# First attention of a four-layer block: 72-row matmuls for the minus-maximum term, and values of four heads at once for a first key tile

## The chip, the cores and the metric

One NeuronCore of one Trainium2 chip runs the whole kernel. The metric is the device time of one execution in microseconds (us). A comparison gives the time of both kernels on the same chip.

## The reference, cut to what matters

Eight sublayers run one after the other on x of 4 x 256 tokens with 128 features. The change lies in the first one, a causal attention of 16 heads with 8 features each:

```
q = relu(ln(x) @ Wq + bq); k = relu(ctx @ Wk + bk); v = relu(ctx @ Wv + bv)
scores = einsum('bqhd,bkhd->bhqk', qh, kh) / sqrt(8)
scores = where(causal, scores, -2**32 + 1)
out = einsum('bhqk,bkhd->bqhd', softmax(scores), vh)
x = x + tanh(g) * layer_norm(out + q, gamma, beta)
```

The other sublayers (a top-2 mixture of experts, a similarity attention, a ternary-weight mixture, an attention, an fp4 network, a divergence attention and a top-1 mixture) are untouched.

## The kernel before, in words

The 1024 tokens are worked on as two halves u = 0 and u = 1 of 512 tokens (two sequences of 256 each, so four tiles of 128). Each half has its own four PSUM banks. Every engine runs one program, cut into phases by `yield`, and a string of digits and letters, `ORDER` (L83), says for all engines in which order the phases of half 0, half 1 and two extra tasks ("t": the ternary weights, "f": the fp4 weights, both VectorE work) follow one another. TensorE executes its instructions strictly in that order.

The first attention splits q and k into three bf16 parts each and lays the nine products of parts side by side, so that one bf16 matmul with a contraction of 72 rows (`SPLIT` = 9 x 8) gives the full-precision score of one head. The parts go to HBM and come back per chunk of four heads (`load_chunk`, L410, on the SP queue). Four heads are a chunk c; there are four chunks for each half.

`slots0` (L60) lays out the 56 slots of a half, in which the chunks overlap:

- `scan` (six for each chunk, `att_scan`, L762): scores with queries on the partitions. Slots i = 0 and 3 take four heads with 128 keys each, the others two heads with 256 keys each; one matmul with `ident_b` as weights adds the causal mask. VectorE takes the row maximum (L1564).
- `top` (`att_top`, L774): VectorE splits minus the maximum into three bf16 parts (L1569 to L1572), TensorE turns them, and ScalarE copies 12 rows (3 parts x 4 heads) of 512 queries into `tops(u)` (L1248), a 128 x 512 bf16 view of `big2`.
- `weigh` (six for each chunk, `att_weigh`, L781): scores again, with keys on the partitions. For each head one 72-row matmul gives the scores (L790), and one 12-row matmul, `pick` against `tops(u)`, adds minus the maximum (L791); `pick` holds ones in the rows of that head and zeros elsewhere in its 128 partitions. Then one matmul adds the mask (L792). g = i % 3 is 0 or 1 for two heads with 256 queries each (the first key tile), and 2 for four heads with 128 queries each (the second key tile). ScalarE takes the exponential of the bank into `exps(u, n)`, one of four buffers (L1254).
- `att_values` (L794), two slots behind its `weigh`: the fp32 product of the exponentials with the values and a column of ones, 9 output columns for each head, at column group 32h of the array, so that head h writes PSUM partitions 32h to 32h + 8. The slots g = 0 and 1 each issue two heads with 256 queries; the slot g = 2 issues four heads with 128 queries. Each of these fp32 matmuls stands as two instructions in the trace. Each call adds 1 to the semaphore `pv`; ScalarE waits for it before it reuses a buffer (L1253) and before it copies the sums (L1256).
- `out` (`att_out`, L810): four transposes of the summed values, which wait for ScalarE's copy (L1257), and VectorE divides (L1577, L1579).

A slot k uses bank k % 3 of its half and waits until the reader of slot k - 3 is done (`chunk_free`, L751).

While half 1 is in its last two chunks, half 0 starts the next sublayer (`l0_ffn`): transposes of the normalised x, router, ranks, places of the tokens on VectorE, eight indirect DMAs on GpSimd that scatter the tokens (L642), and a load of the sorted tokens (L489) that TensorE transposes at L889.

GpSimd sets up constants at the start (L579 to L616): the semaphore `const`, which TensorE waits for with 12 before its first instruction (L745), gets its last increment at L610; after it three `affine_select` fill `pick`.

Of the kernel before, what the change touches and what calls it, by code (L numbers as in the profile page):

```python
# [16 lines left out]
P = 128  # L17
# [3 lines left out]
HEADS, HD = 16, 8  # L21
# [33 lines left out]
HC4 = 4  # L55
CHUNKS = HEADS // HC4
SPLIT = 9 * HD
# [33 lines left out]
def build(nc, a, out):  # L91
# [6 lines left out]
    with ExitStack() as ctx:  # L98
# [3 lines left out]
        def sem(name):  # L102
            return ctx.enter_context(nc.semaphore(name))
# [97 lines left out]
        values0 = FCw[:, :].rearrange("p (t h e) -> p t h e", t=NT, h=HEADS)  # L201
# [19 lines left out]
        def S(what):  # L221
            if what not in sems:
                sems[what] = sem("s_" + what)
            return sems[what]
# [7 lines left out]
        def tok(t, u):  # L232

            return HT * u + t
# [12 lines left out]
        def bank(u, i):  # L247

            return ps[:, 4 * u + i, :]
# [14 lines left out]
        def need(eng, name, u):  # L264
            by, n = number[name]
            eng.wait_ge(S(f"{by}_made{u}"), n)
# [43 lines left out]
        def q_chunk(u, c):  # L310

            return qm[:, u, 2 * (c % 2):2 * (c % 2) + 2, :].rearrange("p a c -> p (a c)").bitcast(BF16).rearrange("p (h t) -> p h t", h=HC4)

        def k_chunk(u, c):

            return late[:, u, c % 2, :].bitcast(BF16).rearrange("p (h t) -> p h t", h=HC4)

        zeros = w14[:, 0:1, 0, :]
        pick = w14[:, 1, :, :].rearrange("p b d -> p (b d)").bitcast(BF16).rearrange("p (h k) -> p h k", h=HC4)
# [5 lines left out]
        def tops(u):  # L325

            return big2[:, u, 0:256].bitcast(BF16)
# [5 lines left out]
        def exps(u, n):  # L333

            return big[:, u, n % 4, :]
# [242 lines left out]
        def _(pool):  # L578
# [7 lines left out]
            nc.gpsimd.memset(w0d[0:P - LAST0, :, 2, :], 0.0).then_inc(S("const"), 1)  # L586
            nc.gpsimd.memset(low9[:, :, :, :], float(P)).then_inc(S("pool"), 1)
            nc.gpsimd.memset(pick, 0.0).then_inc(S("pool"), 1)
            pool.wait_ge(S("pool"), 9)
            nc.gpsimd.affine_select(out=tri_b[:, :], in_=ones_b[:, :], compare_op=ALU.is_gt, fill=0.0, base=0,  # L590
                                    pattern=[[1, P]], channel_multiplier=-1).then_inc(S("const"), 1)
            nc.gpsimd.affine_select(out=low9[:, 0, :, :], in_=low9[:, 0, :, :], compare_op=ALU.is_gt, fill=0.0, base=0,
# [20 lines left out]
            for i in range(3):  # L613
                nc.gpsimd.affine_select(out=pick, in_=pick, compare_op=ALU.not_equal, fill=1.0, base=-HC4 * i,
                                        pattern=[[-1, HC4], [0, P]], channel_multiplier=1).then_inc(S("pool"), 1)
                pool.wait_ge(S("pool"), 10 + i)  # L616
            n_pow = [0]

            def rsqrt():
# [62 lines left out]
        def _(pe):  # L682
            def mm(o, l, r, start=True, stop=True, **at):
                return nc.tensor.matmul(o, l, r, start=start, stop=stop, **at)  # L684

            def turn_weights(L, u):
                for i, groups in enumerate(prep_phases(L)):
                    if u == 0:
                        if i == 0:
                            pe.wait_ge(*{3: (S("ld_rn"), 32), 4: (S("ld_w6"), 96), 5: (S("ld_w4"), 80), 6: (S("ld_w3m"), 48)}[L])  # L690
                            need(pe, f"x{L - 1}", 0)
                            if L in (3, 5):
                                pe.wait_ge(S(f"wq{L}"), 1)
                        else:
                            pe.wait_ge(S("wt"), groups[0][0])
                        for b, (g, tiles) in enumerate(groups):
                            for k, (src, _) in enumerate(tiles):
                                r = src.shape[0]
                                last = nc.tensor.transpose(bk(0, b)[:, k, 0:r], src, ident[0:r, 0:r])
                            last.then_inc(S("wt_ps"), 1)  # L700
                    yield
# [79 lines left out]
            def att_weigh(u, k, c, i):  # L781

                if i == 0:
                    pe.wait_ge(S(f"top{u}"), c + 1)
                b, g = i // 3, i % 3
                k0 = 256 * b + P * (g // 2)
                q0, n, heads = (256 * b + P, P, range(HC4)) if g == 2 else (256 * b, 2 * P, (2 * g, 2 * g + 1))
                o = bank(u, k % 3).rearrange("p (h q) -> p h q", q=n)
                for j, h in enumerate(heads):
                    mm(o[:, j, :], k_chunk(u, c)[0:SPLIT, h, k0:k0 + P], q_chunk(u, c)[0:SPLIT, h, q0:q0 + n], j == 0, False)  # L790
                    mm(o[:, j, :], pick[0:3 * HC4, h, :], tops(u)[0:3 * HC4, q0:q0 + n], False, False)  # L791
                mm(o[:, :, 0:P], ident_b[:, :], causal_t[:, :, :].to_broadcast([P, len(heads), P]), False, True).then_inc(S(f"s_ps{u}"), 1)  # L792

            def att_values(u, c, i):  # L794

                pe.wait_ge(S(f"ex{u}"), 6 * c + i + 1)
                if i == 0:
                    if c:
                        pe.wait_ge(S(f"sum{u}"), c)
                    else:  # L800
                        need(pe, "qt", u)
                b, g = i // 3, i % 3
                t = 2 * b + g // 2
                q0, n, heads = (256 * b + P, P, range(HC4)) if g == 2 else (256 * b, 2 * P, (2 * g, 2 * g + 1))
                for j, h in enumerate(heads):
                    last = mm(bank(u, 3)[32 * h:32 * h + HD + 1, q0:q0 + n], values0[:, tok(t, u), HC4 * c + h, :],
                              exps(u, 6 * c + i)[:, n * j:n * (j + 1)], g < 2, g == 2, tile_position=(0, 32 * h))
                last.then_inc(S(f"pv{u}"), 1)

            def att_out(u, k, c):  # L810

# [5 lines left out]
            def l0_attention(L, u):  # L817
# [24 lines left out]
                for k, (what, c, i) in enumerate(SLOTS0):  # L842
                    if what == "out" and c == CHUNKS - 1:
                        att_values(u, c, 4)
                        att_values(u, c, 5)
                    chunk_free(u, k)
                    if what == "scan":
                        att_scan(u, k, c, i)
                    elif what == "top":
                        att_top(u, k, c)  # L850
                    elif what == "weigh":
                        att_weigh(u, k, c, i)
                    else:
                        att_out(u, k, c)
                    if k >= 2 and SLOTS0[k - 2][0] == "weigh" and what != "out":
                        att_values(u, *SLOTS0[k - 2][1:])
                    yield
# [264 lines left out]
            def l3_ffn(L, u):  # L1122
# [15 lines left out]
                def up(b):  # L1138
                    for g, (b0, _) in enumerate(GROUPS3):
                        if b == b0:  # L1140
                            pe.wait_ge(S(f"tx{u}"), g + 5)
                    if b < E3:
                        pe.wait_ge(S(f"ld_e3_{b}"), 32)
                    else:
                        pe.wait_ge(S(f"ov{u}_{b - E3}"), 32)
                    w = w3a[:, b, :] if b < E3 else ovw1[u][:, b - E3, :]
                    if b >= 2:
                        pe.wait_ge(S(f"h_{u}"), B0 + b - 1)
                    for j in range(4):
                        last = mm(bk(u, b % 2)[:, j, :], w[:, P * j:P * (j + 1)], tokens_t(u)[:, P * b:P * (b + 1)])  # L1150
                    last.then_inc(S(f"up_{u}"), 1)
# [871 lines left out]
```

## Time and profile before

| | us |
|---|---|
| median of three runs | 627.85 (624.0 to 631.09) |
| the profiled execution, its own time | 626.69 |
| its span | 625.0 |
| TensorE busy in the span | 493.8 (79%) |
| VectorE, ScalarE, GpSimd busy | 336.2, 211.5, 77.5 |
| mean granted TensorE clock | 0.789 |

Times inside the span count from its start. The granted clock is 0.50 or 1.00 of 2.4 GHz. PE is TensorE, PEld its weight loads, DVE VectorE, ACT ScalarE, POOL GpSimd, SP the DMA-issuing engine. In a name such as `ps<-qm,late 72*128 72x256`, PSUM is written, 72 rows by 128 columns of weights are held and 72 rows by 256 columns stream through.

### The profile page before, as it was taken

The page shows a single profiled execution, that of the slowest core. Times are in us where ns is not written, and L with a number is a line of the kernel's source. Part 1 is how long each engine was busy: PE and PEld are TensorE (multiplying, and loading weights), DVE is VectorE, ACT ScalarE, POOL GpSimd, SP SyncE. Part 2 cuts the span into 40 slices and gives each one's busy share as a digit, 9 for nine tenths or more (in the row PEclk, how much of TensorE's full clock was granted, in tenths as well). Part 3 has the DMA queues.
Part 4 walks back from the last instruction along what each step waited for, and adds up shares of the span by engine and source line. Part 5 has one row for each costly group of instructions (what it writes and reads, how often), then busy time and mean ns, then how long its engine had stood idle before and what let it go on. Part 6 is the DMA issues. An engine that isn't in the chain of part 4 may idle for free.

```text
span 625.0 us, 8428 instructions
## 1 busy us (share of the span) xinstructions
PE 493.8 (79%) x2949; PEld 351.4 (56%) x2949; DVE 336.2 (54%) x1119; ACT 211.5 (34%) x468; POOL 77.5 (12%) x104
## 2 busy tenths in 40 slices
PE   4589999999989789967779978687674664698791
PEld 2334333444437779966667866576463343577791
DVE  2744322433495635544456867668877966626111
ACT  2211212232124323313057356232631432065560
POOL 5000000000051230141310010000000001301122
PEclk9755555995556889988689999888886786588896
DMA  5796651410006056254721000000000000230632
GB/s 116 224 310 173 206 149 33 133 39 2 0 30 175 15 170 174 79 150 137 236 61 39 1 2 0 1 0 2 0 0 2 1 0 1 63 114 17 171 87 63
DMA packets 63099, 49.61 MB, mean 79 GB/s; under 512 B 5169, under 2 KB 58578, under 8 KB 63058
## 3 DMA queue, kind: packets, MB, share of 16 engines
q1 hardware_dynamic: 59890, 45.34, 25.2%
q0 software_dynamic: 1536, 3.15, 1.6%
q10 hardware_dynamic: 1632, 0.59, 0.4%
q8 instruction: 23, 0.38, 0.3%
q14 instruction: 18, 0.15, 0.1%
HBM read 36.61 MB, written 12.45 MB: 79 GB/s over the span
## 4 chain that ended last, share of the span: by engine, by line
PE 51%; DVE 23%; issue 8%; DMA 6%; POOL 5%; ACT 5%; SPq 1%; POOLq 0%; DVEq 0%
PE ps L684 46%; POOL rstd L623 2%; DVE XN L1446 2%; DVE st L1462 2%; DVE late L1441 2%; DMA big<-xs_rows 1%; DVE X L1715 1%; ACT big L1207 1%; PE ps L709 1%; DVE sc L1487 1%; DVE qm L1441 1%; PE ps L814 1%; DVE qm L1446 1%; POOL xs_rows L642 1%; DMA xs_rows<-XN,pos 1%
## 5 line engine op out<-in xcount | busy, mean ns | idle before, releaser
L623 POOL TENSOR_TENSOR rstd<-veps,neg_half 128x4 f32<-128x4 f32 x22 | 22.4, 1016 | 402.2 <-DVE veps L1445 348.8
L1564 DVE TENSOR_REDUCE sc<-ps 128x2 f32<-128x512 f32 (+1 forms) x48 | 32.6, 691 | 70.8 <-PE ps L684 70.8
L1254 ACT ACTIVATE big<-ps 128x512 f32<-128x512 f32 x48 | 28.6, 597 | 98.8 <-PE ps L684 98.8
L684 PE MATMUL ps<-qm,late 128*128 128x128 f32 (+2 forms) x224 | 54.8, 312 | 1.1 <-ACT big L1179 0.8
L684 PE MATMUL ps<-qm,w_big 128*128 128x128 f32 x344 | 46.6, 286 | 0.0
L684 PEld LDWEIGHTS ps<-qm,w_big 128*128 128x128 f32 x344 | 43.7, 202 | 0.6 <-issue 0.5
L684 PE MATMUL ps<-w2t,big 128*128 128x128 f32 x312 | 39.9, 282 | 2.0 <-ACT big L1304 1.2
L684 PEld LDWEIGHTS ps<-w2t,big 128*128 128x128 f32 x312 | 38.4, 197 | 5.1 <-ACT big L1304 2.7
L684 PE MATMUL ps<-big,FC 128*9 128x256 f32 (+2 forms) x272 | 40.5, 455 | 0.0
L684 PE MATMUL ps<-big,w 12*128 12x128 bf16 (+1 forms) x128 | 39.8, 311 | 0.0
L684 PEld LDWEIGHTS ps<-qm,late 72*128 72x128 bf16 (+1 forms) x224 | 27.2, 156 | 21.9 <-issue 12.7
L1441 DVE TENSOR_TENSOR big<-ps,big 128x384 f32<-128x384 f32 x32 | 17.6, 555 | 34.8 <-PE ps L684 34.8
L1179 ACT ACTIVATE big<-ps 128x512 f32<-128x512 f32 (+3 forms) x46 | 21.8, 497 | 40.6 <-PE ps L684 24.4
L684 PE MATMUL ps<-w_big,big 128*128 128x128 f32 x236 | 33.5, 284 | 2.2 <-ACT big L1179 1.6
L684 PEld LDWEIGHTS ps<-w_big,big 128*128 128x128 f32 x236 | 30.3, 199 | 3.1 <-ACT big L1179 2.4
L1283 ACT ACTIVATE big<-ps 128x384 f32<-128x384 f32 x32 | 15.7, 491 | 48.0 <-PE ps L684 47.8
L1304 ACT ACTIVATE big<-ps,w1s 128x512 f32<-128x512 f32 x36 | 23.2, 690 | 16.0 <-PE ps L684 16.0
L684 PE MATMUL ps<-late,qm 72*128 72x128 bf16 (+1 forms) x128 | 26.8, 333 | 1.8 <-DMA qm<-q_rows 1.8
L1715 DVE SCALAR_TENSOR_TENSOR X<-ps,cw,X 128x128 f32<-128x128 f32 x72 | 20.2, 343 | 14.0 <-PE ps L684 13.9
L1446 DVE TENSOR_SCALAR XN<-X,mv,rstd 128x128 f32<-128x128 f32 x64 | 17.8, 342 | 18.2 <-POOL rstd L623 18.2
L684 PEld LDWEIGHTS ps<-big,w 12*128 12x128 bf16 x128 | 12.3, 96 | 24.0 <-issue 16.8
L684 PE MATMUL ps<-x_parts,w1t 128*128 128x512 f32 x72 | 23.5, 441 | 1.0 <-ACT big L1304 1.0
(318 smaller groups left out, 942.2 us busy)
## 6 DMA issues: line engine op xcount, KB each, us to landing
w_big<-in_L_ffn_W SPq DMA_DIRECT2D x16, 256.0 KB, 6.6
big<-xs_rows SPq DMA_DIRECT2D x12, 256.0 KB, 3.3
ys_rows<-big SPq DMA_DIRECT2D x12, 256.0 KB, 2.5
k_rows<-big SPq DMA_DIRECT2D x6, 384.0 KB, 4.9
q_rows<-big SPq DMA_DIRECT2D x6, 384.0 KB, 5.6
late<-k_rows SPq DMA_DIRECT2D x8, 288.0 KB
qm<-q_rows SPq DMA_DIRECT2D x8, 288.0 KB
w12n<-in_L_ffn_W SPq DMA_DIRECT2D x9, 256.0 KB, 3.7
```

Of the source, the lines that this page charges most:

```text
L623: nc.gpsimd.tensor_tensor(rstd[:, k, :], veps[:, k, :], neg_half[:, :], ALU.pow).then_inc(S("rstd"), 1)
L642: nc.gpsimd.indirect_dma_start(xs_rows[u], bass.IndirectOffsetOnAxis(ap=pos[:, u, HT * k + t:HT * k + t + 1], axis=0), XN[:, tok(t, u), :] ...
L684: return nc.tensor.matmul(o, l, r, start=start, stop=stop, **at)
L1179: return nc.scalar.activation(o, i, ACT.Copy)
L1254: nc.scalar.activation(exps(u, n), bank(u, k % 3), ACT.Exp, scale=ATT).then_inc(S(f"ex{u}"), 1)
L1283: nc.scalar.activation(gated(u, b), lanes(u, b, 0), ACT.Silu).then_inc(S(f"g_{u}"), 1)
L1304: nc.scalar.activation(hidden(u, s % 4), bank(u, s % 3), ACT.Silu, scale=w1s[:, 0, s:s + 1]).then_inc(S(f"h{u}"), 1)
L1441: return nc.vector.tensor_tensor(o, x, y, op)
L1446: return nc.vector.tensor_scalar(o, x, s1, s2, op0, op1)
L1462: last = nc.vector.bn_stats(st[:, u, t, :], z[:, t, :])
L1564: last = nc.vector.tensor_reduce(to, bank(u, k % 3).rearrange("p (h k) -> p h k", h=4 if g < 0 else 2), AX, ALU.max)
L1715: last = nc.vector.scalar_tensor_tensor(out=xt, in0=bk(u, 3)[:, t, :], scalar=cw[:, tok(t, u), n:n + 1], in1=xt, op0=ALU.mult, op1=ALU.add)
```

## The change

The 12-row matmuls become 72-row matmuls, as the scores are: `pick` and `tops(u)` are both taken in their first 72 partitions. So that rows 12 to 71 of `tops(u)` hold zeros, GpSimd clears both of them at the start, ahead of the constants. And `att_values` does nothing for i = 0 and 3; for i = 1 and 4 it issues all four heads of the first key tile, 256 queries each, taking the first two heads from the exponentials of the slot before, and adds 2 to `pv`.

```diff
@@ gpsimd
             nc.gpsimd.memset(pick, 0.0).then_inc(S("pool"), 1)
-            pool.wait_ge(S("pool"), 9)
+            for u in range(2):
+                nc.gpsimd.memset(tops(u), 0.0).then_inc(S("pool"), 1)
+            pool.wait_ge(S("pool"), 11)
...
-                pool.wait_ge(S("pool"), 10 + i)
+                pool.wait_ge(S("pool"), 12 + i)
@@ att_weigh
-                    mm(o[:, j, :], pick[0:3 * HC4, h, :], tops(u)[0:3 * HC4, q0:q0 + n], False, False)
+                    mm(o[:, j, :], pick[0:SPLIT, h, :], tops(u)[0:SPLIT, q0:q0 + n], False, False)
@@ att_values
+                if i % 3 == 0:
+                    return
                 pe.wait_ge(S(f"ex{u}"), 6 * c + i + 1)
-                if i == 0:
+                if i == 1:
                     if c:
                         pe.wait_ge(S(f"sum{u}"), c)
                     else:
                         need(pe, "qt", u)
-                b, g = i // 3, i % 3
-                t = 2 * b + g // 2
-                q0, n, heads = (256 * b + P, P, range(HC4)) if g == 2 else (256 * b, 2 * P, (2 * g, 2 * g + 1))
-                for j, h in enumerate(heads):
-                    last = mm(bank(u, 3)[32 * h:32 * h + HD + 1, q0:q0 + n], values0[:, tok(t, u), HC4 * c + h, :],
-                              exps(u, 6 * c + i)[:, n * j:n * (j + 1)], g < 2, g == 2, tile_position=(0, 32 * h))
-                last.then_inc(S(f"pv{u}"), 1)
+                b, last = i // 3, i % 3 == 2
+                t, q0, n = (2 * b + 1, 256 * b + P, P) if last else (2 * b, 256 * b, 2 * P)
+                for h in range(HC4):
+                    src = exps(u, 6 * c + i)[:, P * h:P * (h + 1)] if last else exps(u, 6 * c + i - 1 + h // 2)[:, n * (h % 2):n * (h % 2 + 1)]
+                    ins = mm(bank(u, 3)[32 * h:32 * h + HD + 1, q0:q0 + n], values0[:, tok(t, u), HC4 * c + h, :], src,
+                             not last, last, tile_position=(0, 32 * h))
+                ins.then_inc(S(f"pv{u}"), 1 if last else 2)
```

## Rows read from the trace of the kernel before

**Rows 1.** The page: the chain that ended last, by engine

```profile
PE 51%; DVE 23%; issue 8%; DMA 6%; POOL 5%; ACT 5%; SPq 1%; POOLq 0%; DVEq 0%
```

**Rows 2.** Chain that ended last: start, us, what

```profile
63.78 36.33 PE ps L684 x166
```

**Rows 3.** Windows: length, PE, PEld, DVE, ACT, POOL busy, granted clock, DMA

```profile
38.28:63.57 25.29, 25.29 (x119) 10.28 (x120) 10.09 (x21) 4.65 (x8) 0.00 (x0) 0.50 0.78 217
63.57:109.00 45.43, 45.43 (x206) 16.18 (x205) 11.81 (x32) 10.02 (x17) 0.00 (x0) 0.50 0.43 123
109.00:139.90 30.90, 30.54 (x227) 14.02 (x227) 12.37 (x35) 10.02 (x18) 0.00 (x0) 1.00 0.31 90
...
147.30:177.00 29.70, 27.00 (x136) 12.66 (x136) 17.71 (x82) 6.43 (x12) 2.02 (x2) 0.50 0.00 1
```

**Rows 4.** Timeline, half clock: start, us; a two-head weigh slot, to the next matmul

```profile
63.57 0.42 PE L684 MATMUL ps<-qm,late 72*128 72x256 bf16 x1
...
63.92 0.10 PEld L684 LDWEIGHTS ps<-big,w 12*128 12x128 bf16 x1 [0.41 <-issue]
...
65.08 0.64 PE L684 MATMUL ps<-late,qm 72*128 72x256 bf16 x2
```

**Rows 5.** Timeline, half clock: a scan slot, in which all matmuls have 72 rows

```profile
61.02 0.58 PEld L684 LDWEIGHTS ps<-late,qm 72*128 72x128 bf16 x4
61.23 0.63 PE L684 MATMUL ps<-late,qm 72*128 72x128 bf16 x4
...
61.65 0.63 PE L684 MATMUL ps<-causal_b,ident_b 128*128 128x512 bf16 x1
```

**Rows 6.** Timeline, half clock: starts of a four-head weigh slot and of four-head values

```profile
69.18 0.29 PE L684 MATMUL ps<-qm,late 72*128 72x128 bf16 x1
...
71.45 0.60 PE L684 MATMUL ps<-big,FC 128*9 128x256 f32 x2
...
74.67 0.62 PE L684 MATMUL ps<-big,FC 128*9 128x128 f32 x8
...
75.22 0.61 PE L684 MATMUL ps<-late,qm 72*128 72x256 bf16 x2
```

**Rows 7.** Timeline, full clock: the same kinds of slot

```profile
110.10 0.23 PE L684 MATMUL ps<-qm,late 72*128 72x128 bf16 x1
...
111.70 0.60 PE L684 MATMUL ps<-big,FC 128*9 128x256 f32 x4
...
112.24 0.39 PE L684 MATMUL ps<-late,qm 72*128 72x256 bf16 x2
...
117.13 0.63 PE L814 MATMUL ps<-ident,big 128*128 128x128 f32 x4 [0.18 <-ACT big L1179]
...
119.72 0.39 PE L684 MATMUL ps<-late,qm 72*128 72x256 bf16 x2
...
120.06 0.27 PE L684 MATMUL ps<-qm,late 72*128 72x256 bf16 x1
...
121.02 0.28 PE L684 MATMUL ps<-qm,late 72*128 72x256 bf16 x1
```

**Rows 8.** Timeline, half clock: two-head values around the last slots before the clock rises

```profile
106.06 1.03 PE L684 MATMUL ps<-big,FC 128*9 128x256 f32 x4
...
107.99 1.03 PE L684 MATMUL ps<-big,FC 128*9 128x256 f32 x4
108.95 0.43 PE L684 MATMUL ps<-late,qm 72*128 72x256 bf16 x2
```

**Rows 9.** Timeline of POOL and SP: set-up, and half 0's scatter and load

```profile
2.90 0.52 POOL L588 MEMSET w<- 128x512 bf16 x1
...
5.81 0.15 POOL L610 IOTA iota<- 128x16 f32 x1
...
177.25 1.18 POOL L642 DMA_INDIRECT xs_rows<-XN,pos  x1 [15.20 <-DVE pos L1647]
...
188.60 2.03 SPq L489 DMA_DIRECT2D big<-xs_rows  x4
```

## The prediction

> **What bounds the kernel now.** I read the chain by engine first: TensorE carries 51% of the span, VectorE 23% [rows 1]. The chain in order of time then shows where: from 38.3 to 147.3 us it is TensorE almost without a break, one piece alone being 36.3 us long with 166 instructions [rows 2]. The windows say the same of the whole first attention [rows 3]: in 109 us (38.3 to 147.3) TensorE is busy throughout, VectorE and ScalarE for a third or less. They also show the granted clock: 0.50 (1.2 GHz) until 109.0, 1.00 (2.4 GHz) until 139.9, then 0.50 again. So a microsecond that TensorE saves before 147.3 is a microsecond of the kernel, until another engine is late. After 147.3 half 1 runs alone beside half 0's normalisation and routing, where VectorE is busy 17.7 of 29.7 us; there TensorE's savings count only in part.
>
> Last, the timeline says what a slot costs. "Busy" hides it, because a matmul's bar includes its drain; I take differences of starts.
>
> **Part 1, 72 rows in place of 12.** A two-head weigh slot has five matmuls of 256 columns and takes 1.51 us (63.57 to 65.08) at the half clock [rows 4]. The row of the weight load shows the reason: the load for the 12-row matmul starts only 0.35 us after the 72-row matmul before it, idle for "issue", where nothing in the profile releases it. Between 72-row and 128-row matmuls there is no such hole: in a scan slot four 72-row matmuls of 128 columns take 0.42 us, 0.105 each, their loads pulled ahead, and the 128-row mask follows at once [rows 5]. The trace has no 72-row `pick` matmul, so I price it by this nearest row: 0.105 for 128 columns, 0.21 for 256, 0.43 for 512. The slot becomes 5 x 0.213 = 1.07, so 0.44 less. A four-head weigh slot runs from 69.18 to 71.45, 2.27 us [rows 6]; it becomes 8 x 0.107 + 0.43 + 0.11 = 1.39, 0.88 less.
>
> At the full clock the two-head slot takes 0.96 (120.06 to 121.02), the four-head slot 1.60 (110.10 to 111.70), a scan slot of two 72-row matmuls and a mask 0.34 (119.72 to 120.06), so 0.11 for each [rows 7]. The slots become 0.55 and 8 x 0.055 + 0.21 + 0.10 = 0.75: 0.41 and 0.85 less. The hole costs about 0.1 us at either clock. There are 32 two-head and 16 four-head weigh slots (2 halves x 4 chunks x 4 and 2): 28 us of TensorE time. Bounds for the unknown: if a 72-row load next to a 72-row matmul of other weights could not be pulled ahead, each would cost its 0.15 us (four in 0.58, rows 5), and the gain would be gone; if the holes vanish fully, it is what I summed.
>
> The Trainium skill ("TensorE: Matmul & The Clock Gate", section "The mechanism") says that loads overlap with matmuls in flight only when their row groups differ. By that rule the new form would expose all of its loads. The trace disagrees for scans, where all loads share the rows and still run ahead [rows 5]; what the rule would give, some 645 us, is the third rival.
>
> **Part 2, four heads at once.** Two-head values of 256 columns take 0.96 us (107.99 to 108.95) [rows 8], of which 0.85 is one head's fp32 stream: the two heads run beside one another in their column groups. Four heads with 128 columns take 0.55 (74.67 to 75.22), that is 0.43 of stream and 0.12 of exit [rows 6]: four column groups run beside one another too. So four heads with 256 columns should take 0.96, and the second call disappears with its entry hole of 0.11: 1.07 less for each of the 16 merges at the half clock. At the full clock a call takes 0.54 (111.70 to 112.24) [rows 7]: 0.63 less. If the four streams of 256 columns shared something, the bound is no gain, 0; but the 128-column row speaks against that.
>
> The merged call comes where the second one came, two slots behind its exponentials. `pv` jumps by 2; ScalarE's buffer waits ask for the first unit of a pair only three slots later, behind the merged call: nothing.
>
> **GpSimd's two clears.** Each is the shape of the clear of `pick`, 0.52 us; `const` is complete at 5.96 instead and would be at 7.0 [rows 9], and TensorE waits for its data until about 7.8: hidden, and 0.1 to 1 us if not. The first reciprocal root may start 0.9 us late; TensorE is busy with k and v for 2 us more than that.
>
> **What is late next.** The removed first values stood between the fourth weigh slot and an `out`, covering ScalarE's exponential (0.6) and copy (0.6). Now one scan slot stands there. Already at 117.1 TensorE waits for that copy [rows 7]. There are three such places before 147.3: about 1 us each, 3 us.
>
> **The sum, clock first.** With the clock of each slot as before, the 109 us hold 24 two-head, 12 four-head slots and 12 merges, 8 of these at the half clock: 24 x 0.43 + 12 x 0.86 + 8 x 1.07 + 4 x 0.63 = 31.7, less 3 = 29 us. But the clock need not stay. At 109.0 it rose after values, a four-head scan and values with no 12-row matmul since 105.5 [rows 8, 3], and stayed low in every stretch in which the 12-row matmuls and their holes stood. After the change such holes are left only around values and tops. I therefore expect the clock to rise in the first chunks, by the first `out` at the latest, and to hold until half 0 is done.
>
> Then: up to that `out` four two-head and two four-head slots and two merges go at the half clock, 4 x 0.44 + 2 x 0.88 + 2 x 1.07 = 5.7 us of 25.3. The remaining 83.7 us (63.6 to 147.3) hold 20 two-head slots (0.55), 10 four-head (0.68 to 0.75), 10 merged values (0.63), 10 others (0.44), 8 four-head and 17 two-head scans (0.45, 0.33), 5 tops (0.42) and 3 outs (0.43), all at the full clock: 17.8 + 10.7 + 9.2 + 2.1 + 1.3 = 41, with 3 of waits 44 us. That saves 39.7, and 45.4 with the start. Engines that could stop it: ScalarE has some 27 us of work there, VectorE some 30.
>
> **After 147.3.** Half 1 has 8 two-head, 4 four-head slots and 4 merges left, 11 us of TensorE. VectorE's chain for half 0 (norm, routing) is not touched; TensorE arrives early at the turn of its x and waits: 2.3 saved there, 1 more up to the places of the tokens. From those places at 177.25 to the load at 188.6 GpSimd and DMA carry half 0 [rows 9], and its tokens land by about 191.5 where TensorE came at 193.0: 1.5 to 2 more. Together 5.2 of the 11. All that follows moves as a block.
>
> Sum: 626.7 - 45.4 - 5.2 = **576 us** against the profiled execution's own time, which is 1.2 below the median of the runs.
>
> **Rivals.** (1) The clock keeps its present pattern or half of it: 29 + 4 to 5 saved, 593. For it: between 56.5 and 63.6 scans and transposes ran almost without holes and the clock stayed low (a scan slot of that stretch stands in [rows 5]). (2) The clock stays low throughout the attention, since half of the fp32 values that preceded the rise are gone: the 109 us become 24 x 1.07 + 12 x 1.28 of weigh, 12 x 1.07 + 12 x 0.66 of values, 33 of scans, tops and outs, 3 of waits, 98 in all; 11 + 5 saved, 611. (3) The slower side: the loads of `pick` and scores are exposed, since all use the same rows. It decides from 0.14 us for each of 304 matmuls on (43 us of TensorE gains over 304); at the full 0.15 us of a load, with the clock low as holes return, weigh slots cost 1.82 and 2.64, the 109 us become 132, and the time about 645. Against it: the scan row. (4) The merged values run one pair after another: part 1 alone remains, 4 to 8 us above the forecast, 583.
>
> **Chances.** High clock, 576: 0.60 (its own range 568 to 585). Rival 4: 0.07. Rival 1: 0.19. Rival 2: 0.09. Rival 3 and waits that eat the gain: 0.05. The range 566 to 602 holds the first three. A measurement here tells about 1% from no change: faster 0.95, same 0.02, slower 0.03.
>
> **What would show it.** Right: `pick` matmuls as 72x256 with starts 0.11 or 0.21 apart and no load idle for "issue" between them; merged values as eight instructions of 256 columns in 1.0 us (half) or 0.6 (full clock); clock 1.00 from about 58 us on; half 0's attention over by about 102, its scatter near 127; TensorE waiting for a `big` copy before the outs. Wrong: loads that begin only after the matmul before; a low clock between 60 and 100; waits of TensorE for q and k chunks, whose loads now have less time (the second pair is asked for right behind 1 MB of weights); waits for VectorE's maxima.

## The result, and the profile after

| | before | after |
|---|---|---|
| median of four runs each, us | 626.22 (624.0 to 631.09) | 576.01 (575.74 to 588.49) |
| ratio | | 0.919, 95% interval 0.913 to 0.925 |

The forecast was 576.0. The agreement to the last digit is luck: the terms behind it were not all right, and the same kernel, measured again twice, gave 578.9 and 578.1. Some executions of one and the same kernel take over 1.5% longer than its shortest, at a lower mean granted clock, and the ratios in this document leave those out. The execution that was profiled is such a one, 588.49 us (span 586.8); the other three lie within 0.5 us of 576. So I set two more profiles of the unchanged kernel beside it, from the runs e1_again (span 578.7) and e11_changed_beside (span 574.3).

From the page of after: TensorE's busy time, the granted clock in 40 slices, the chain by engine.

```profile
PE 439.3 (75%) x2949; PEld 347.0 (59%) x2949; DVE 335.7 (57%) x1119; ACT 210.9 (36%) x468; POOL 78.3 (13%) x106
...
PEclk9759559965688899788799999897876966598896
...
PE 41%; DVE 27%; issue 11%; DMA 8%; POOL 6%; ACT 5%; SPq 1%; POOLq 0%; DVEq 0%
```

TensorE is busy 54 us less than before, and its part of the chain is 41% where it was 51% [rows 1]; DMA's is 8% where it was 6%. The slots themselves, from the timeline of after (start, us, engine, line, operation; the helper's line is L686 now):

```profile
38.34 0.42 PE L686 MATMUL ps<-big,w 72*128 72x256 bf16 x1
38.56 0.42 PE L686 MATMUL ps<-qm,late 72*128 72x256 bf16 x1
...
39.41 0.42 PE L686 MATMUL ps<-big,w 72*128 72x256 bf16 x1
...
41.12 0.31 PE L686 MATMUL ps<-qm,late 72*128 72x128 bf16 x1
...
42.53 1.04 PE L686 MATMUL ps<-big,FC 128*9 128x256 f32 x8
43.51 0.44 PE L686 MATMUL ps<-late,qm 72*128 72x256 bf16 x2
...
46.95 0.23 PE L686 MATMUL ps<-qm,late 72*128 72x128 bf16 x1 [0.57 <-DVE sc L1568]
...
47.72 0.62 PE L686 MATMUL ps<-big,FC 128*9 128x256 f32 x8
48.27 0.39 PE L686 MATMUL ps<-late,qm 72*128 72x256 bf16 x2
...
57.52 0.59 PE L686 MATMUL ps<-late,qm 72*128 72x128 bf16 x4 [2.75 <-DMA qm<-q_rows]
```

At the half clock `pick` (`big,w`) now follows the scores after 0.22 us, and one two-head slot is 38.34 to 39.41, 1.07 us, where it was 1.51 [rows 4]. The four-head slot is 41.12 to 42.53, 1.41, where it was 2.27 [rows 6]. The eight instructions of the merged values take 0.98 (42.53 to 43.51), where one pair of heads took 0.96 [rows 8]. At the full clock the four-head slot takes 0.77 (46.95 to 47.72; 1.60 in [rows 7]) and the merged values 0.55. All four column groups run beside one another.

The last line is what the forecast had named only among the signs of "wrong": TensorE waits 2.75 us for the loads of half 0's third chunk. What the clock did about it, from the windows of after (length, busy PE, PEld, DVE, ACT, POOL, granted clock, DMA share, GB/s):

```profile
38.17:54.77 16.60, 15.24 (x132) 9.37 (x132) 10.41 (x27) 5.24 (x9) 0.00 (x0) 0.84 0.98 258
54.77:57.52 2.75, 0.01 (x2) 0.03 (x1) 1.14 (x5) 0.60 (x1) 0.00 (x0) 0.96 1.00 243
57.52:88.60 31.08, 30.67 (x193) 17.73 (x193) 9.33 (x21) 8.82 (x15) 0.00 (x0) 0.51 0.68 191
88.60:113.81 25.21, 22.75 (x269) 13.64 (x268) 12.50 (x36) 12.77 (x23) 0.00 (x0) 1.00 0.39 114
```

It had risen in the first chunk (the matmuls are at the full rate from 43.8 on). It fell at the end of the wait, at 57.3, and stayed at 0.50 for 31 us, to 88.0. Before the change everything up to 109.0 was at 0.50 [rows 3], and from 38 us on no chunk was waited for.

The two GpSimd clears and the scatter, from POOL's timeline of after:

```profile
3.36 0.97 POOL L590 MEMSET big<- 128x512 bf16 x2
...
6.72 0.16 POOL L612 IOTA iota<- 128x16 f32 x1
...
9.10 1.04 POOL L625 TENSOR_TENSOR rstd<-veps,neg_half 128x4 f32<-128x4 f32 x1
...
138.54 1.18 POOL L644 DMA_INDIRECT xs_rows<-XN,pos  x1 [13.12 <-DVE pos L1651]
```

The clears cost 0.97 together and the last constant comes at 6.72 in place of 5.81 [rows 9]; TensorE's first transpose starts at 8.04, still released by the load of C.

The ledger over the whole span, in us from its start. The last four columns are told below; e1_again and e11 are the changed kernel, e9 and e12 are not.

| | before | after | e1_again | e11 | e9 | e12 |
|---|---|---|---|---|---|---|
| last out of half 0 | 148.08 | 113.81 | 102.86 | 99.25 | 97.58 | 96.16 |
| first scatter of half 0 | 177.25 | 138.54 | 127.59 | 123.98 | 122.32 | 120.90 |
| first scatter of half 1 | 214.24 | 173.93 | 162.69 | 160.08 | 158.09 | 156.40 |
| a reciprocal root, fourth sublayer on | 360.55 | 322.26 | 313.43 | 308.63 | 306.13 | 303.53 |
| end of span | 625.0 | 586.8 | 578.7 | 574.3 | 569.8 | 569.4 |

### The profile page after: what moved, and what is told of

It is laid out like the page before. It is cut to its first block, busy times and chain, and to the rows that moved or that the text cites. A ratio compares the mean times of both kernels' runs of the same rounds, so it can differ in the third digit from the quotient of the medians.

```text
span 586.8 us, 8430 instructions
## 1 busy us (share of the span) xinstructions
PE 439.3 (75%) x2949; PEld 347.0 (59%) x2949; DVE 335.7 (57%) x1119; ACT 210.9 (36%) x468; POOL 78.3 (13%) x106
## 4 chain that ended last, share of the span: by engine, by line
PE 41%; DVE 27%; issue 11%; DMA 8%; POOL 6%; ACT 5%; SPq 1%; POOLq 0%; DVEq 0%
PE ps L686 35%; POOL rstd L625 3%; DMA qm<-q_rows 2%; DVE st L1466 2%; DVE XN L1450 2%; DVE late L1445 2%; DMA big<-xs_rows 1%; DVE X L1719 1%; ACT big L1211 1%; DMA xs_rows<-XN,pos 1%; PE ps L711 1%; DVE sc L1491 1%; DVE qm L1445 1%; DVE qm L1450 1%; POOL xs_rows L644 1%
## 5 line engine op out<-in xcount | busy, mean ns | idle before, releaser
L686 PE MATMUL ps<-qm,late 128*128 128x128 f32 (+2 forms) x224 | 47.4, 305 | 6.0 <-DVE sc L1568 4.7
L686 PE MATMUL ps<-qm,w_big 128*128 128x128 f32 x344 | 46.3, 285 | 0.5 <-ACT big L1287 0.5
L686 PEld LDWEIGHTS ps<-qm,w_big 128*128 128x128 f32 x344 | 43.3, 200 | 1.1 <-ACT big L1287 0.7
L686 PEld LDWEIGHTS ps<-w2t,big 128*128 128x128 f32 x312 | 38.5, 197 | 5.1 <-ACT big L1308 2.6
L686 PE MATMUL ps<-w2t,big 128*128 128x128 f32 x312 | 40.0, 282 | 2.0 <-ACT big L1308 1.2
L686 PEld LDWEIGHTS ps<-qm,late 72*128 72x128 bf16 (+1 forms) x224 | 28.8, 164 | 13.0 <-DVE sc L1568 5.3
L686 PE MATMUL ps<-w_big,big 128*128 128x128 f32 x236 | 33.0, 281 | 1.6 <-ACT big L1183 1.6
L686 PE MATMUL ps<-big,w 72*128 72x128 bf16 (+1 forms) x128 | 33.3, 306 | 0.0
L686 PEld LDWEIGHTS ps<-w_big,big 128*128 128x128 f32 x236 | 30.0, 197 | 2.4 <-ACT big L1183 2.4
L686 PE MATMUL ps<-late,qm 72*128 72x128 bf16 (+1 forms) x128 | 23.8, 302 | 4.6 <-DMA qm<-q_rows 4.6
L686 PE MATMUL ps<-big,FC 128*9 128x256 f32 (+2 forms) x272 | 24.9, 413 | 0.0
L686 PE MATMUL ps<-x_parts,w1t 128*128 128x512 f32 x72 | 23.6, 442 | 0.9 <-ACT big L1308 0.9
L655 POOL DMA_INDIRECT qm<-ys_rows,pos x16 | 15.6, 978 | 57.4 <-DMA ys_rows<-big 53.1
```

The source lines that it names most:

```text
L655: nc.gpsimd.indirect_dma_start(picked(u, k)[:, t, :], None, ys_rows[u], bass.IndirectOffsetOnAxis(ap=pos[:, u, HT * k + t:HT * k + t + 1], ...
```

## The experiments

**e1_again: the changed kernel once more.**

> The changed kernel as it is, for a second profile. My theory of the profile of after: TensorE waited 2.75 us for the q and k of chunk 2 (54.8 to 57.5), the granted clock fell in that wait and came back only at 88, and that is why this one execution took 588.5 where the others took 576. So: a profile of 574 to 577 has a shorter wait there, or one in which the clock does not fall, and a granted clock of 1.00 through 60 to 85; its first attention of half 0 ends near 101 instead of 113. Rival: the 12 us come from elsewhere (a later sublayer); then the stretch from 38 to 113 us is the same in both profiles. Time 576, within 574 to 589.

578.92 us (574.86 to 580.47), ratio 0.924 (0.915 to 0.932). Its chain of waits, in order of time, and its windows:

```profile
47.18 9.97 DMA qm<-q_rows
57.28 15.12 PE ps L686 x146
```

```profile
50.00:57.28 7.28, 3.82 (x34) 2.67 (x33) 4.93 (x15) 2.26 (x4) 0.00 (x0) 0.93 1.00 264
57.28:62.00 4.72, 4.71 (x32) 2.83 (x33) 0.95 (x2) 1.18 (x2) 0.00 (x0) 0.50 0.86 262
62.00:70.00 8.00, 8.00 (x90) 4.80 (x89) 4.12 (x9) 3.54 (x6) 0.00 (x0) 0.93 0.93 271
70.00:102.86 32.86, 29.58 (x343) 18.52 (x341) 16.67 (x47) 16.73 (x30) 0.00 (x0) 1.00 0.61 167
```

The wait is there again and is not shorter (3.46 us at 57.28), but this time the clock was low behind it for about 6 us (to 63.1) and not for 31. So the theory's "shorter wait" was wrong, and its clock was right. The same 146 instructions took 15.1 us here and 22.9 in the profile after. Half 0's last out comes 11 us earlier, and the span is 8 us shorter. So what sets these two executions apart is the clock behind the wait, not the wait.

**e2_rows_only: 72 rows, values as before. e3_values_only: merged values, 12 rows.**

```diff
e2
-                if i % 3 == 0:
-                    return
...
e3
-                    mm(o[:, j, :], pick[0:SPLIT, h, :], tops(u)[0:SPLIT, q0:q0 + n], False, False)
+                    mm(o[:, j, :], pick[0:3 * HC4, h, :], tops(u)[0:3 * HC4, q0:q0 + n], False, False)
```

(e2 restores all of `att_values`; e3 leaves out the clears.)

> Part 1 alone: 72 rows (and the cleared tops), values as before in pairs of heads. My theory: nearly all of the gain is here, the holes and the clock: merged values are worth 0.63 us at the full clock for 12 merges before half 0 is done and about 1.5 after, 9 us, less 3 us of waits for the copies that the first values had covered: about 582, 6 above the changed kernel. Rival (the two parts are worth about the same, and the clock rises only with both): about 600.

> Part 2 alone: four heads at once, the 12-row matmuls kept. My theory: 12 merges save 11 us at the clocks of before, less 3 of waits, plus 2 later: 616 if the clock keeps its pattern. But the clock rose at 109 us after two calls of fp32 values close together, and merged calls leave more of the alternating 12-row matmuls between them: if it stays low throughout, the 109 us become about 119 and the kernel about 633. I expect 616 to 633, and the granted clock in 38 to 147 us decides where. Rival (merged values are what let the clock rise): below 605.

Part 1 alone: 586.55 us (580.09 to 592.47), ratio 0.931 (0.920 to 0.942). Part 2 alone: 632.48 us (630.82 to 633.21), ratio 1.012 (1.004 to 1.020), slower than before. The wait for loads is in e2's profile too (3.06 us), with the clock low behind it until 84.9; that profile is of an execution of 588.8 us. Windows of e2 and then of e3:

```profile
50.00:60.00 10.00, 6.23 (x49) 3.79 (x49) 6.85 (x22) 2.26 (x4) 0.00 (x0) 0.88 0.96 241
60.00:80.00 20.00, 20.00 (x115) 9.48 (x114) 4.91 (x11) 4.77 (x8) 0.00 (x0) 0.50 0.92 249
...
90.00:120.00 30.00, 28.83 (x296) 16.34 (x296) 14.96 (x50) 14.30 (x25) 0.00 (x0) 1.00 0.34 99
```

```profile
60.00:80.00 20.00, 20.00 (x132) 9.76 (x130) 9.45 (x24) 5.68 (x10) 0.00 (x0) 0.76 0.95 269
...
90.00:120.00 30.00, 29.59 (x151) 11.20 (x150) 8.96 (x27) 6.45 (x11) 0.00 (x0) 0.50 0.30 86
120.00:150.00 30.00, 29.15 (x156) 10.68 (x155) 4.92 (x15) 7.91 (x14) 0.00 (x0) 0.50 0.07 20
```

In e3 the instructions are cheaper and the kernel is slower: the stretch at the full clock that before had from 109.0 to 139.9 [rows 3] is gone, and a shorter one at 60 to 80 doesn't pay for it. The full clock of e3 (61.8 to 72.0) and the one of before (to 139.8) end right behind 12-row slots, where no wait of TensorE stands in the trace. With the rows changed, the same edit is worth about 5 us by the ratios (0.931 against 0.924 of e1_again, 8 us by the medians), and the intervals overlap, so its size isn't shown. The parts aren't additive: by the ratios -43, +7 and together -48 us, where the sum would be -36. The traces put that down to the clock; no run holds the clock fixed.

**e4_64_rows and e7_65_rows: where the hole comes from.**

```diff
-                    mm(o[:, j, :], pick[0:SPLIT, h, :], tops(u)[0:SPLIT, q0:q0 + n], False, False)
+                    mm(o[:, j, :], pick[0:64, h, :], tops(u)[0:64, q0:q0 + n], False, False)
```

(65 in place of 64 in e7.)

> The changed kernel with pick and tops taken in 64 rows instead of 72 (rows 12 up are zeros in both, so the result is the same). It asks what the hole of 0.1 us belongs to. Theory A (the hole stands wherever a matmul fits a smaller row tile, 64 or 32, and its neighbour needs the whole array): the hole is back, starts of 256-column matmuls 0.32 apart at the half clock, the time as with part 2 alone, 615 to 633. Theory B (the hole belongs to few rows, 12, or to a load of few rows): no hole, 576. The Trainium skill (TensorEngine Tiling (Array Packing), section Key Properties) says that a change of the tiling mode drains TensorE and lists 64 rows as a mode of its own: by that page, A.

> The changed kernel with 65 rows instead of 72 in the matmuls that add minus the maximum. The run with 64 rows had its hole back (starts 0.32 to 0.36 us apart, 618.5 us). Theory A: what opens the hole is that the tile of rows becomes smaller than the whole array, and from 65 rows on it is the whole array: no hole, starts 0.21 and 0.11 us apart at the two clocks, 574 to 582. Rival B: the hole comes from row counts that differ between neighbours: the hole stays, and the time is 605 to 625.

64 rows: 618.52 us (600.85 to 631.6); even the shortest of the four is 20 us above the longest with 65 rows. 65 rows: 578.48 us (576.91 to 580.53), ratio 0.928 (0.918 to 0.938), the time of 72. Weight loads of a two-head weigh slot, first with 64 rows (half clock), then with 65 (full clock):

```profile
60.23 0.10 PEld L686 LDWEIGHTS ps<-big,w 64*128 64x128 bf16 x1 [0.41 <-issue]
60.55 0.10 PEld L686 LDWEIGHTS ps<-qm,late 72*128 72x128 bf16 x1 [0.22 <-issue]
60.88 0.10 PEld L686 LDWEIGHTS ps<-big,w 64*128 64x128 bf16 x1 [0.22 <-issue]
61.20 0.10 PEld L686 LDWEIGHTS ps<-causal_t,ident_b 128*128 128x128 bf16 x1 [0.22 <-issue]
```

```profile
69.08 0.10 PEld L686 LDWEIGHTS ps<-qm,late 72*128 72x128 bf16 x1
69.20 0.10 PEld L686 LDWEIGHTS ps<-big,w 65*128 65x128 bf16 x1
69.31 0.10 PEld L686 LDWEIGHTS ps<-qm,late 72*128 72x128 bf16 x1
```

With 64 rows every load is idle for "issue" and they start 0.32 us apart; with 65 they start 0.11 apart without a hole, although 65 and 72 differ. Rows 66 to 72 change nothing, the 65th changes everything. That speaks for the size of the tile of rows and against "unequal row counts". The Trainium skill ("TensorEngine Tiling (Array Packing)", section "Key Properties") says that a change of tiling mode, not of tile alone, drains TensorE, and under "Available Configurations" it lists modes of 32, 64 and all 128 rows; these two runs agree. The profile of e4, of its longest execution, has the clock at 0.50 from 40 to 150 us, and the four times scatter over 31 us: what the hole costs in time is thus the hole and the clock together.

**e5_free_loads and e6_free_loads_before: the loads out of the weights' way.**

```diff
+E_AT = (18, 22, 26, 32, 33, 34, 35, 36, 37)
...
-                    if u == 0 and k % 4 == 0 and k // 4 < E0:
-                        e = k // 4
+                    if u == 0 and k in E_AT:
+                        e = E_AT.index(k)
...
-                    if u == 0 and k in (18, 22):
-                        v = (k - 18) // 4
+                    if u == 0 and k in (20, 24):
+                        v = (k - 20) // 4
```

> The changed kernel with one thing moved: SyncE issues the first expert layer's weights later, in the slots 18, 22, 26 and 32 to 37 instead of every fourth slot from 0 (and the zero writes two slots later), so that the loads of the key and query chunks 2 and 3 no longer stand behind blocked weight issues in its queue. Theory A: the 2.75 us for which TensorE waits for qm in the profile after (3.46 in its repeat) is a wait for loads held up in SyncE's queue, and what it costs is more than itself, because the granted clock falls behind it. Then the wait is gone or under 0.5 us, the clock keeps 1.00 from its rise to the end of half 0's attention, and the time is 563 to 570, with less scatter between executions. Rival B: the loads are late for another reason (the rows are stored late, or the chunk's buffer comes free late); then the wait stays and so does the time, 574 to 580. Rival C: the wait goes and the weights are now late at the experts, 576 or above.

> The same move of SyncE's weight loads made in the kernel before, without the change. The kernel before reaches its chunks later, so the loads have time. Theory A (the move helps only because the changed kernel is ahead of its loads): no DMA wait to remove, 622 to 629. Rival: the move helps by itself, by less DMA traffic beside the first slots, 610 to 620; then the gain of the kernel with the move isn't owed to the wait.

What stood in the way, from SyncE's timeline of after, and from its chain in order of time:

```profile
43.45 0.36 SPq L389 DMA_DIRECT2D w_big<-in_L_ffn_Wg  x1
...
48.18 0.37 SPq L412 DMA_DIRECT2D qm<-q_rows  x1
...
50.91 7.71 SPq L389 DMA_DIRECT2D w_big<-in_L_ffn_Wg  x1
```

```profile
46.95 0.85 PE ps L686 x9
...
47.82 0.32 SPq L412
...
48.18 9.20 DMA qm<-q_rows
```

The load's issue isn't late: it comes right behind the weigh slot that was the last to read its buffer. The transfer is slow. It lands at about 57.4, 9.2 us later, with the DMA share at 0.98. SyncE had issued four experts' weights (2.1 MB) from 33.8 us on and the four loads for half 1's first chunks (1.2 MB, 40.85 to 43.03) ahead of it; how much of that was still under way at 48.18 the trace doesn't say. With the change made to the loads in the kernel before, nothing happens: 629.17 us, ratio 1.002 (0.997 to 1.008). In the changed kernel (e5) the time is 581.51 us (580.67 to 582.28), not the 563 to 570 expected. The wait had gone from where it was and stood at half 1's chunk, from e5's waits of TensorE (us in total, times, longest) and windows:

```profile
PE ps L687 <- DMA qm<-q_rows: 3.6, 1, 3.6
```

```profile
50.00:60.00 10.00, 9.71 (x106) 6.64 (x107) 7.74 (x20) 5.24 (x9) 0.00 (x0) 1.00 1.02 299
...
80.00:90.00 10.00, 6.38 (x49) 3.49 (x46) 3.19 (x8) 1.75 (x3) 0.00 (x0) 0.68 1.05 293
```

The clock held from 50 to 80 us, as theory A had it, and fell at the new wait (at 83.5). The mechanism stands, my placing of the weights was bad: five experts' weights and more than 1 MB for the second block stood in SyncE's queue ahead of the load issued at 77.2 (the six experts that e9's text names are one too many).

**e8_early_copy: ScalarE's copy ahead.**

```diff
                     if what == "top":
+                        if c:
+                            act.wait_ge(S(f"pv{u}"), 6 * c)
+                            copy(summed(u), bank(u, 3)).then_inc(S(f"sum{u}"), 1)
                         act.wait_ge(S(f"s_ps{u}"), k + 1)
...
-                    elif what == "out":
+                    elif what == "out" and c == CHUNKS - 1:
```

> The changed kernel with ScalarE's copy of the summed values (128x512, 0.59 us) of chunks 0 to 2 issued ahead of the copy of the maxima of the same boundary instead of behind it, so that it has run before the transposes of out come up. The profile after shows TensorE idle 0.41 us until this copy at the outs, as the prediction had it (there about 1 us each). Theory A: the wait for the copy goes, six outs by 0.4 us, and the copy of the maxima is not pushed into the path: 572 to 575. Rival B: the copy of the maxima comes up to 0.6 us later and the weigh slot behind it waits for it: 576 to 580.

573.76 us (571.11 to 577.01), ratio 0.919 (0.910 to 0.928); the two kernels beside it that kept the old order took 578.5 (e7) and 581.5 (e5). The changed kernel itself did not run in that job, and its ratios elsewhere, 0.919 and 0.924, are not clear of this one; so the gain is shown by the traces rather than by the times. TensorE's waits for the copy between 38 and 130 us, in e1_again's profile and then in e8's:

```profile
PE ps L818 <- ACT big L1183: 4.5, 5, 1.2
```

```profile
PE ps L818 <- ACT big L1183: 1.1, 1, 1.1
```

One of five is left, half 0's last out, which the edit leaves as it was. The second to fourth outs (half 0's, half 1's, half 0's) come at 73.66, 83.47 and 93.28 in e1_again, 9.8 us apart, and at 70.33, 79.37 and 88.17 in e8, 8.8 to 9.0 apart: 0.8 to 1.0 for each.

**e9_paced_loads and e10_paced_and_early_copy: the loads spread.** The diff of e5 with other slots; e10 is e9 with e8's edit.

```diff
+E_AT = (0, 4, 17, 31, 34, 37, 45, 47, 49)
...
-                    if u == 0 and k in (18, 22):
+                    if u == 0 and k in (20, 25):
...
-                    if u == 0 and k == 36:
+                    if u == 0 and k == 50:
```

(and 38, 40, 44 become 52, 53, 54.)

> The changed kernel with SyncE's loads spread: the first expert layer's weights in the slots 0, 4, 17, 31, 34, 37, 45, 47 and 49, the zero writes in 20 and 25, and the loads for the second block (w1, qv, w2, router) in 50 to 54 instead of 36 to 44. The run e5_free_loads took the wait at the third chunk away and had a 3.6 us wait for half 1's chunk (issued at 74.8 behind six experts' weights) in its place, at 581.5 us. Theory A: each such wait costs its own length and, in some executions, the granted clock behind it; with neither, the clock is 1.00 from about 50 until half 0's attention ends, which comes 5 us earlier than in e1_again's profile (102.9), and the time is 565 to 571. Rival B: the stream of 10 MB in this stage keeps the DMA engines full whatever the order, a load is late somewhere, and the time stays 574 to 580. Rival C: the loads for the second block come late and VectorE or TensorE waits for them at 130 to 160: 576 or above.

> The same together with the early copy of e8_early_copy (573.8 us there). If the waits for loads and for the copy are separate costs, this is 3 us below e9_paced_loads: 562 to 568. If the clock holds TensorE or VectorE's maxima are the bound behind them, it equals e9_paced_loads.

e9: 574.04 us (571.58 to 580.97), ratio 0.919 (0.904 to 0.935). e10: 568.63 us (566.16 to 572.49), ratio 0.905 (0.901 to 0.908). In e9's profile no wait for chunks is left, and the clock holds:

```profile
50.00:60.00 10.00, 9.22 (x99) 6.32 (x96) 8.22 (x24) 4.63 (x8) 0.00 (x0) 1.00 1.05 303
...
90.00:100.00 10.00, 9.19 (x111) 5.95 (x109) 3.77 (x17) 5.76 (x11) 0.00 (x0) 1.00 0.99 262
```

Half 0's last out is at 97.58, 5.3 us before e1_again's, as theory A said. The DMA share is as high here as beside the waits, and the clock stays at 1.00, so busy DMA engines alone don't bring it down. The median of e9 is 3 us above the band of theory A all the same; the profiled execution, 571.58, is at the edge of it, and one of the four took 581.0, which I can't explain. The gain of e10 over e9 is 5 us where 3 were expected.

**e11_changed_beside and e12_best_again: the two on one chip.**

> The changed kernel unchanged, beside e12_best_again on one chip, since e10_paced_and_early_copy was measured in another job than the changed kernel. Over the earlier runs it took 574.9 to 588.5 us: 574 to 581 here. If the gains of e9 and e10 were a difference between chips, the two come out alike.

> The kernel of e10_paced_and_early_copy once more. If the waits for loads (2.75 to 3.5 us, and the clock behind them) and for the copies (1.2 us each of which the profile of e10 has one) are what it saves, it stays 6 to 10 us under the changed kernel: 566 to 571.

The changed kernel 578.07 us (573.35 to 578.84), the kernel of e10 570.29 (566.18 to 574.32), six runs each: 0.987 of the changed kernel, both as expected. So this version beats the kernel before and the changed one. The windows of e11's profile hold a surprise:

```profile
38.00:50.00 12.00, 12.00 (x77) 6.58 (x76) 4.24 (x9) 3.58 (x6) 0.00 (x0) 0.50 0.88 247
50.00:60.00 10.00, 9.78 (x99) 6.23 (x98) 8.26 (x23) 4.04 (x7) 0.00 (x0) 0.92 0.96 279
```

Here the clock rose only at 51.6. TensorE had no wait for the third chunk, and the clock stayed at 1.00 from there to 107; with a span of 574.3 this is the shortest of the three profiles of the changed kernel. A rise 9 us earlier, as in e1_again, was worth nothing while the loads weren't ready.

Side by side, all profiles of kernels with 72 or 65 rows (us from the start of the span):

| profile | TensorE's longest wait for a chunk, and its end | clock at 0.50 |
|---|---|---|
| after | 2.75, to 57.52 | 57.3 to 88.0 |
| e1_again | 3.46, to 57.28 | 56.3 to 63.1 |
| e2 | 3.06, to 58.38 | 57.6 to 84.9 |
| e7 | 2.41, to 57.34 | 57.7 to 61.1 |
| e8 | 2.39, to 56.02 | 56.2 to 59.6 |
| e5 | 3.62, to 85.08 | 83.5 to 90.4 |
| e9, e10, e11, e12 | none | not between its rise and half 0's last out |

The clock fell at the wait in six of six, and held in the four without one. It mostly came back within 7 us; the two long stretches belong to the two profiled executions above 588 us.

## Why the prediction was right, point by point

**The slots.** Forecast and measured: two-head weigh 1.07 and 1.07 at the half clock; four-head 1.39 and 1.41, at the full clock 0.75 and 0.77; merged values 0.96 and 0.98, at the full clock 0.54 and 0.55. The choice to price the unseen 72-row `pick` by the scan row [rows 5] was the step that carried most, and it held. The bound beside it, loads exposed (rival 3, 645 us), did not come: 72-row loads run ahead of 72-row matmuls of other weights. The sentence of the Trainium skill on which it rested ("TensorE: Matmul & The Clock Gate", section "The mechanism": overlap only when row groups differ) is contradicted by e7's loads 0.11 us apart. Rival 4 is out by the 0.98. Rivals 1 and 2 (593 and 611, by a clock that stays low) did not come either; the profile after, at 588.5 with 31 us at the half clock, is the nearest thing to rival 1 that was seen. Some of the sum's own prices for the full clock were off by little and against one another: four-head slots were summed at 0.68 and measured 0.77, merged values at 0.63 (measured 0.55), values of 128 columns at 0.44 (measured 0.34).

**The clock.** "Rises in the first chunks, by the first out at the latest, and holds until half 0 is done" was right for the rise in the three profiles of the changed kernel (43.6, 42.6, 51.6 us). Its ground was weaker than it reads: the clock of before did not stay low wherever the 12-row matmuls stood, since the slot from 120.06 to 121.02 [rows 7] is one of them at the full clock. "Holds" was right only in e11's. In the other two the clock fell at a wait that the sum did not have. That is the step which failed: the sum named what would be late next on ScalarE and left the chunk loads to the list of signs. The runs showed in its place a wait of 2.75 to 3.5 us and 6 to 31 us of the half clock behind it; in e9, e10 and e12, with the loads spread, "holds" came true. In the forecast's favour: that price is in no row of the kernel before. Whether the wait could have been worked out stays open. The windows of before have 217 GB/s over 25.3 us up to 63.57 [rows 3], 5.5 MB, and by the forecast's own slots TensorE is at the third chunk about 21 us after 38.3. At the 258 GB/s of after the 5.5 MB need 21 us, which is a draw; at the 334 to 343 GB/s that before reaches at 38 to 42 and 60 to 62 us they need 16 to 17. But the sum should have set the two side by side.

**The ScalarE copy.** "About 1 us each, 3 us": TensorE waits for it at four outs up to half 0's last, 0.82 each in e1_again and e11 (3.3 in all, 2.9 in the profile after), not at the first. e8 gets 0.8 to 1.0 back for each that it moves. Right.

**The clears.** Right: 0.97 for both, hidden, and the first reciprocal root 0.8 late (9.10 against 8.28). The first weigh slot starts at 38.17 in after and at 38.28 in before, so neither shows.

**The two sums.** The attention was to save 45.4 us. By the last out of half 0 it saved 34.3 in the profile after, 45.2 in e1_again, 48.8 in e11. The parts, with the forecast's ends of them (the first weigh slot, the end of the first out, the wait before half 0's last out):

| us | forecast | after | e1_again | e11 |
|---|---|---|---|---|
| first weigh slot starts at | 38.3 | 38.2 | 37.2 | 36.9 |
| from there to the end of the first out | 19.6 | 15.0 | 15.0 | 17.9 |
| from there to the last out's wait | 44.0 | 59.8 | 49.8 | 43.6 |

Where nothing was waited for (e11), the 44 us of the full clock were right to 0.4. In e1_again the 5.8 us that the wait and the clock behind it cost were made up by a start 1 us earlier and by a clock that rose 9.6 us before the first out's end, where the sum had the half clock up to it: 4.6 us. That the attention's total came out right there is luck. Behind the attention 5.2 were to come: 4.4 came up to the first scatter (127.59 in e1_again; "near 127"), 1.9 more up to half 1's. But "all that follows moves as a block" was wrong by some 2 to 5 us. In e1_again 51.6 us are saved at half 1's scatter and 46.3 at the end. 5.3 us are given back between them, 4.4 of these by the reciprocal root at 313.43 (47.1). 3.0 of the 4.4 lie in two stretches with nearly the same instructions and a lower clock. Windows of before, then the same stretches of e1_again:

```profile
279.59:293.91 14.32, 10.49 (x64) 9.13 (x62) 6.00 (x14) 3.74 (x6) 1.05 (x2) 0.88 0.41 120
293.91:320.84 26.93, 19.08 (x114) 16.64 (x114) 14.44 (x50) 9.71 (x48) 8.76 (x9) 0.81 0.55 165
```

```profile
229.23:245.79 16.56, 12.56 (x68) 11.18 (x66) 6.02 (x14) 3.75 (x6) 1.04 (x1) 0.79 0.38 109
245.79:273.49 27.70, 20.02 (x114) 17.72 (x114) 14.46 (x50) 9.91 (x48) 8.75 (x10) 0.75 0.54 162
```

In the profile after 2.1 us are given back, in e11's 3.5. So 576 came out right with errors of 1 to 6 us of opposite signs. The sum had nothing for the wait and its clock, nor for what was given back late; and it had nothing for an earlier rise of the clock, an earlier start of the attention, or the 1 us more that came up between the scatters. The result of either sign lies inside the likeliest case's own range of 568 to 585.

**Open.** Why the clock rises at 43 in some executions and at 51.6 in another, with the same instructions, and why it came back within 7 us in most and after 27 and 31 in two, isn't settled. That what is given back late is owed to the clock is read from the windows and was not tried. A kernel with the clears taken out of GpSimd's set-up was not tried either.

## What to carry to other kernels

A matmul of few rows among matmuls of many can cost more than its stream: look at the weight loads for idle time by "issue", and try zero rows until both fill the same tile of the array. Price such an edit together with the clock, and test the parts alone: an edit that saves instruction time (the merged values) made this kernel 1% slower where it stood alone, and its profile has 10 us of the full clock in the attention where before had 31. When a stage becomes twice as fast, list every load that it consumes with its issue and landing times; halving the stage halves their time, and a short wait can cost the clock for far longer than it lasts.

## What the runs showed of the hardware that was not expected

- One row decides: next to 72-row matmuls, 64 rows leave a hole of 0.11 us at each change (0.32 us apart in place of 0.21), 65 rows none. In time it is 601 to 632 against 577 to 581 us, the granted clock included.
- Six waits of TensorE of 2.4 to 3.6 us each brought the granted clock from 1.00 to 0.50, for 3.4 to 7 us in four profiles and for 27 and 31 us in two; the waits of 0.8 us before the outs did not. With 12-row matmuls the clock also fell without a wait (at 139.8 in before, at 72.0 in e3).
- The load waited for in the profile after took 9.2 us from issue to landing for 288 KB, behind 3.3 MB issued in the 14 us before it, of which 2.1 MB were weights that nobody needed yet; with the weights spread, TensorE did not wait for it. The Trainium skill ("DMA: Bandwidth & Descriptors", section "Queues, rings and completion order") says that each DMA engine takes the descriptors of a ring in their order; the runs e5 and e9 agree with it, since moving the issues moved the wait (to half 1's chunk, 3.6 us) and then removed it, but no run here tries the order inside a ring by itself.
